# Seven 128-row slots of a routed feed-forward layer: own entry lists read ahead, rows four deep, transposes two slots ahead

**Profiler page.** How to read it: one execution, slowest core, us unless ns; L and a number is a source line. 1 busy time by engine, 2 the same in 40 slices (tenths; PEclk the granted TensorE clock), 3 DMA queues, 4 the chain that set the end, 5 groups by cost and what they waited for, 6 DMA issues and landing times. The chain is left out here.

```text
span 785.6 us, 21529 instructions
## 1 busy us (share of the span) xinstructions
PE 686.1 (87%) x6200; PEld 551.0 (70%) x6201; DVE 563.3 (72%) x1549; ACT 422.1 (54%) x754; POOL 296.9 (38%) x253
## 2 busy tenths in 40 slices
PE   1679887879787988958999999999999999998874
PEld 1256555547464756646888889888888888987663
DVE  5697979778886969788666666667667676675452
ACT  5666566463745555544555555554555545555452
POOL 2032322205050504150355445554455444554231
PEclk9999999989999999999999999999999999999998
DMA  9501260605142342311233233333333333332221
GB/s 290 201 7 50 38 152 28 161 28 147 41 100 89 56 130 58 108 29 42 49 63 56 58 61 64 60 56 58 62 65 60 54 59 61 67 60 44 54 49 21
DMA packets 53895, 57.65 MB, mean 73 GB/s; under 512 B 12916, under 2 KB 48628, under 8 KB 53848
## 3 DMA queue, kind: packets, MB, share of 16 engines
q1 hardware_dynamic: 38168, 38.42, 18.1%
q0 software_dynamic: 15680, 18.69, 14.9%
HBM read 38.53 MB, written 18.55 MB: 73 GB/s over the span
## 5 line engine op out<-in xcount | busy, mean ns | idle before, releaser
L1061 PE MATMUL bank<-W,arena 128*128 (+1 forms) x2304 | 320.2, 276 | 34.7 <-DVE arena L794 32.2
L1049 PE MATMUL bank<-rows,W 128*128 128x256 f16 x2304 | 320.1, 276 | 18.4 <-ACT arena L519 16.8
L1061 PEld LDWEIGHTS bank<-W,arena 128*128 128x128 f16 x2304 | 218.1, 99 | 91.3 <-DVE arena L794 48.5
L1049 PEld LDWEIGHTS bank<-rows,W 128*128 (+1 forms) x2304 | 223.9, 99 | 53.3 <-ACT arena L519 22.1
L450 POOL DMA_INDIRECT out<-arena,slot_add x71 | 120.4, 1696 | 178.5 <-ACT arena L610 168.7
L526 ACT ACTIVATE arena<-bank,par 128x256 f32<-128x256 f32 x256 | 134.0, 559 | 80.4 <-PE bank L1049 72.9
L793 DVE TENSOR_SCALAR arena<-arena,par 128x256 f16<-128x256 f32 x284 | 102.4, 361 | 75.7 <-ACT arena L526 53.2
L794 DVE SCALAR_TENSOR_TENSOR arena<-arena,par 128x256 f16<-128x256 f32 x284 | 138.6, 488 | 10.0
L405 POOL DMA_INDIRECT lists<-entry,place x64 | 80.0, 1250 | 107.5 <-DVE entry L787 90.4
L439 POOL DMA_INDIRECT rows<-xhl_rows,slot_list x71 | 77.6, 1092 | 59.3 <-PE bank L1107 20.1
L526 ACT ACTIVATE arena<-bank,PT 128x256 f32<-128x256 f32 x128 | 69.5, 560 | 40.0 <-PE bank L1049 28.7
(11 more groups left out here) (150 smaller groups left out, 507.3 us busy)
## 6 DMA issues: line engine op xcount, KB each, us to landing
stage<-in_w SPq DMA_DIRECT2D x16, 1024.0 KB, 8.9
b2row<-in_b SPq DMA_DIRECT2D x39, 128.0 KB
arena<-in_x SPq DMA_DIRECT2D x8, 512.0 KB, 9.8
xhl_rows<-W SPq DMA_DIRECT2D x8, 512.0 KB
out<-arena SPq DMA_DIRECT2D x8, 512.0 KB, 2.9
W<-in_w SPq DMA_DIRECT2D x2, 1024.0 KB, 9.4
rows<-xhl_rows,slot_list POOLq DMA_INDIRECT x71
out<-arena,slot_add POOLq DMA_INDIRECT x71
```

The costliest lines, as they stand in the source:

```text
L1049: ins = T.matmul(ps_e[k % RING][:, 0:ROWS], weights(w, wp * HALF + c * H + j * P, P), rhs[:, 2 * xp + c, :], start=n == 0, stop=n == 3 * K ...
L1061: ins = T.matmul(ps_y[u][:, t * D:(t + 1) * D], hhl[i % RING][:, hp, t * P:(t + 1) * P], weights(w, (2 + wp) * HALF + j * D, D), start=(j, ...
```

**Starting point.**

- time, median of 3 runs: 794.11 us (791.99 to 796.04)
- profiled execution, own time: 787.41 us
- span of the profiled execution: 785.6 us
- mean granted TensorE clock: 0.977
- PE busy: 686.1 us (87%)
- DVE busy: 563.3 us (72%)
- ACT busy: 422.1 us (54%)
- POOL busy: 296.9 us (38%)

**Task.**

```python
x = L0_attn_x                                  # (8, 512, 256)
xn = _layernorm(x)
# branch 1: gated linear scan along the sequence
g, v, d = xn @ Wg + bg, xn @ Wv + bv, xn @ Wd + bd
r = linear_scan(sigmoid(g) * tanh(v), 0.001 + 0.998 * sigmoid(d))
# branch 2: every token goes through its best 2 of 8 experts, and all through a shared one
scores = sigmoid(xf @ Wgate.T + bg + bias)     # xf: 4096 x 256
top_scores, top_idx = top_k(scores, 2)
h = gelu(einsum('td,ehd->teh', xf, W1) + b1)   # H = 1024 per expert
eo = einsum('teh,edh->ted', h, W2) + b2
combined = sum over the 2 chosen experts of eo * score
shared = gelu(xf @ Ws1.T + bs1) @ Ws2.T + bs2
out = x + r + shared + combined
```

**Patch.** The lists of the seven small slots get one buffer, `small_list`. SyncE reads all seven after large slots 2 and 3 and before its loop over the later large slots, where before each was read two slots ahead into the shared `slot_list`. Gathered and turned rows of small slots have four buffers, each half the size of a large slot's. The gathers of small slots are issued up to four slots ahead. TensorE transposes the rows of small slot n+2 in slot n, after the third pair of steps; those of slot 33 are turned in the last large slot (31), after its step 6. ScalarE's copy of slot 33's rows stands between slot 31 and slot 32; those of slots 34 to 38 stay after the third gelu of the slot before. VectorE no longer copies a small slot's list, and waits for the earlier scatter just before it writes `y_sb`.

```diff
+DEEP = 4
+        small_list = sb("small_list", [P, SMALL, 2], U32)
+        xg_small, xgT_flat = ([r[:, (i % 2) * 1024 + (i // 2) * 512:(i % 2) * 1024 + (i // 2) * 512 + 512]
+                               for i in range(DEEP)] for r in rows)
...
 # SyncE
             def slot(n, u):
                 a, s = look_up(n)
-                sp.wait_ge(rowsT_ps, n - 1)
-                sp.wait_ge(entries_ok, n - 1)
-                (entries_small if is_small(n) else entries)(a, u)
+                if not is_small(n):
+                    sp.wait_ge(rowsT_ps, n - 1)
+                    sp.wait_ge(entries_ok, n - 1)
+                    entries(a, u)
                 sp.wait_ge(y_ok, S_A + n - 1 + 2)
                 second_bias(s, u)
 
-            with sp.Fori(0, BIG // 2 - 1) as it:
+            for n in range(2, 4):
+                slot(n, n % 2)
+            for n in range(BIG, SLOTS):
+                a, s = look_up(n)
+                sp.dma_start(small_list[:, n - BIG, :], list_dram[bass.ds(a, SROWS), :]).then_inc(small_in, 16)
+            with sp.Fori(0, BIG // 2 - 2) as it:
                 for u in range(2):
-                    slot(it * 2 + 2 + u, u)
+                    slot(it * 2 + 4 + u, u)
             for n in range(BIG, SLOTS):
                 slot(n, n % 2)
...
 # GpSimd
+                if is_small(n):
+                    m = n - BIG
+                    pool.wait_ge(rowsT_ps, BIG - 2 + m % 2 + 1 if m < DEEP else n - DEEP + 1)
+                    if m == 0:
+                        pool.wait_ge(small_in, 16 * SMALL)
+                    pool.indirect_dma_start(
+                        xg_small[m % DEEP], None, xhl_dram,
+                        bass.IndirectOffsetOnAxis(ap=small_list[:, m, 0:1], axis=0)).then_inc(small_rows_in[m % DEEP], 16)
+                    return
...
             for n in range(SLOTS):
-                if n + 2 < SLOTS:
+                if n + 2 < BIG:
                     gather(n + 2)
+                elif n < BIG:
+                    gather(n + 2)
+                    gather(n + 4)
+                elif n + 4 < SLOTS:
+                    gather(n + 4)
...
-                scatter_add(n, first=n == 0)
+                scatter_add(n)
...
 # ScalarE
-                    if k == 2 and not final:
+                    if k == 2 and BIG < n < SLOTS - 1:
                         rows_T(n + 1, 1 - u)
...
             slot(BIG - 1, 1)
+            rows_T(BIG + 1, 1)
             for n in range(BIG, SLOTS):
-                small_slot(n, n % 2, final=n == SLOTS - 1)
+                small_slot(n, n % 2)
...
 # VectorE
+                if is_small(n):
+                    dve.wait_ge(add_out[u], landed(n, u))
                 V.scalar_tensor_tensor(out=chunks(y_sb[u][:, 0:c * D], c), ...)
...
-                    if j == 7:
+                    if j == 7 and not is_small(n + 1):
                         keep_entries(n + 1, 1 - u, first)
...
-                    if k == 3 and not final:
-                        keep_entries(n + 1, 1 - u)
...
 # TensorE
                     if j == 2:
                         row_transposes(n + 1, 1 - u)
+                    if j == 6 and is_small(n + 1):
+                        row_transposes(n + 2, u)
...
-                    if k == 0 and not final:
-                        row_transposes(n + 1, 1 - u)
+                    if k == 2 and n + 2 < SLOTS:
+                        row_transposes(n + 2, u)
```

More of the change, by code:

```diff
@@ L141, in layer @@
         xgT = [rows[1][:, i * 1024:(i + 1) * 1024].rearrange("p (q n) -> p q n", q=4) for i in range(2)]
-        xgT_small = [rows[1][:, i * 1024:i * 1024 + 512].rearrange("p (q n) -> p q n", q=4) for i in range(2)]
+        xg_small, xgT_flat = ([r[:, (i % 2) * 1024 + (i // 2) * 512:(i % 2) * 1024 + (i // 2) * 512 + 512]
+                               for i in range(DEEP)] for r in rows)
+        xgT_small = [r.rearrange("p (q n) -> p q n", q=4) for r in xgT_flat]
         h32 = [arena[:, i * ROWS:(i + 1) * ROWS] for i in range(RING)]
@@ L244, in layer @@
         list_in = [sem(f"list_in{i}") for i in range(2)]
+        small_in = sem("small_in")
         b2_in = [sem(f"b2_in{i}") for i in range(2)]
         rows_in = [sem(f"rows_in{i}") for i in range(2)]
+        small_rows_in = [sem(f"small_rows_in{i}") for i in range(DEEP)]
         add_ok, entries_ok = sem("add_ok"), sem("entries_ok")
@@ L333, in entries @@
                             "(p t) c -> p t c", t=2)).then_inc(list_in[u], 16)
-                    def entries_small(a, u):
-                        sp.dma_start(slot_list[u][:, 0, :], list_dram[bass.ds(a, SROWS), :]).then_inc(list_in[u], 16)
                     def second_bias(s, u):
@@ L430, in _, with gather @@
                     fill_entries(b + 1)
-            def gather(n, first=False):
+            def gather(n):
+                if is_small(n):
[7 more added lines that the diff above has]
+                    return
                 u = n % 2
-                if not first:
+                if n >= 2:
                     pool.wait_ge(rowsT_ps, n - 1)
                 pool.wait_ge(list_in[u], (n - u) * 8 + 16)
-                for t in range(1 if is_small(n) else 2):
+                for t in range(2):
                     pool.indirect_dma_start(
@@ L441, in gather, with scatter_add @@
                         bass.IndirectOffsetOnAxis(ap=slot_list[u][:, t, 0:1], axis=0)).then_inc(rows_in[u], 16)
-            def scatter_add(n, first=False):
+            def scatter_add(n):
                 u = n % 2
                 pool.wait_ge(add_ok, n + 1)
-                if not first:
-                    pool.wait_ge(add_out[1 - u], landed(n + 1, 1 - u) if u == 0 else landed(n + 1, 0))
+                if n:
+                    pool.wait_ge(add_out[1 - u], landed(n + 1, 1 - u))
                 for t in range(1 if is_small(n) else 2):
+                    to = small_list[:, n - BIG, 0:1] if is_small(n) else slot_add[u][:, t, 0:1]
                     pool.indirect_dma_start(
-                        out, bass.IndirectOffsetOnAxis(ap=slot_add[u][:, t, 0:1], axis=0),
+                        out, bass.IndirectOffsetOnAxis(ap=to, axis=0),
                         y_sb[u][:, t * D:(t + 1) * D], None, compute_op=ALU.add).then_inc(add_out[u], 16)
@@ L455, in _ @@
             pool.wait_ge(ev_ps, EVENTS * (SEQS - 1))
-            gather(0, first=True)
-            gather(1, first=True)
+            gather(0)
+            gather(1)
             for n in range(SLOTS):
-                if n + 2 < SLOTS:
+                if n + 2 < BIG:
                     gather(n + 2)
+                elif n < BIG:
[3 more added lines that the diff above has]
+                    gather(n + 4)
                 if n == 0:
                     pool.wait_ge(o_out, 16 * SEQS)
-                scatter_add(n, first=n == 0)
+                scatter_add(n)
             for u in range(2):
@@ L530, in rows_T @@
                 act.wait_ge(rowsT_ps, n + 1)
-                c = 512 if is_small(n) else 1024
-                A(rows[1][:, u * 1024:u * 1024 + c], ps_t16[:, 0:c], ACT.Copy).then_inc(rowsT_ok, 1)
+                if is_small(n):
+                    A(xgT_flat[(n - BIG) % DEEP], ps_t16[:, 0:512], ACT.Copy).then_inc(rowsT_ok, 1)
+                else:
+                    A(rows[1][:, u * 1024:(u + 1) * 1024], ps_t16, ACT.Copy).then_inc(rowsT_ok, 1)
             def gelu_pair(ev, m, k, p):
@@ L609, in weigh @@
                     y = y_sb[u][:, t * D:(t + 1) * D]
-                    ins = A(y, y, ACT.Copy, scale=slot_add[u][:, t, 1:2].bitcast(F32))
+                    by = small_list[:, n - BIG, 1:2] if is_small(n) else slot_add[u][:, t, 1:2]
+                    ins = A(y, y, ACT.Copy, scale=by.bitcast(F32))
                 ins.then_inc(add_ok, 1)
@@ L620, in slot, with small_slot @@
                         rows_T(n + 1, 1 - u)
-            def small_slot(n, u, final=False):
+            def small_slot(n, u):
                 act.wait_ge(par_ok, n + 1)
@@ L1101, in row_transposes @@
                 tiles = 1 if is_small(n) else 2
-                pe.wait_ge(rows_in[u], landed(n, u) + 16 * tiles)
+                if is_small(n):
+                    m = n - BIG
+                    pe.wait_ge(small_rows_in[m % DEEP], m // DEEP * 16 + 16)
+                else:
+                    pe.wait_ge(rows_in[u], (n - u) * 16 + 32)
                 pe.wait_ge(rowsT_ok, n)
+                src = xg_small[(n - BIG) % DEEP].unsqueeze(1) if is_small(n) else xg[u]
                 for q in range(4):
@@ L1106, in row_transposes @@
                         o = (q * tiles + t) * P
-                        ins = T.transpose(ps_t16[:, o:o + P], xg[u][:, t, q * P:(q + 1) * P], ident[:, :])
+                        ins = T.transpose(ps_t16[:, o:o + P], src[:, t, q * P:(q + 1) * P], ident[:, :])
                 ins.then_inc(rowsT_ps, 1)
@@ L1183, in first_layer @@
                 if is_small(n):
```

(2 more changed lines are left out.)

**Forecast.** TensorE was taken to bound the second stage; from 794.1 us, 1 us won in the small slots and 8 us lost at the start of the large slots gave 801 us, range 796.5 to 805.

**Outcome.** Change in run time: +0.89%.

| | before | after |
|---|---|---|
| time, median of 29 runs each | 791.99 us | 797.76 us |
| ratio, 95% interval | | 1.0089 (1.0068 to 1.0110) |
| profiled execution, own time | 787.41 us | 797.34 us |
| span | 785.6 us | 795.5 us |
| PE busy | 686.1 us | 686.9 us |

The account below looks back on a forecast made before the run.

Parts of the forecast that it names:

- The start of the large slots: At slot 4: seven reads delay its list to near 408 us, rows arrive near 415 us, TensorE stands about 8 us.
- the landing: Slot 4's gathered rows arriving after two gathers: an estimated 2 us before TensorE can use them, near 415 us.
- The look-up price: SyncE's burst after slot 3: 1.33 or 2.09 us a look-up, 0.34 us an issue, seven about 12 to 14 us.
- The forecast of 801 us: Whole kernel: 794.1 - 1 + 8 = 801 us, range 796.5 to 805; chance of slower 0.75.
- Paid once, never given back: After slot 4: GpSimd and SyncE catch up in the next slot, but nothing later gives the 8 us back.
- The small slots: Slots 33 to 38: the longest wait mostly goes, later ones lose some 0.2 us each; 1 us won in all.
- the same gelu: Slots 34 to 38: ScalarE's copy stays after the gelu following the previous slot's weighing; only its transpose wait, some 0.2 us, goes.
- the six waits: Small slots: TensorE's waits before the next slot's first pair, 9.4 us in all, the first and longest 2.2 us.
- The other side: SyncE's burst: loads overlap issues, seven reads cost 2.4 us, slot 4's rows arrive near 405 us, only the tail counts: 793 us.

**Why the prediction came out as it did.**

**The main cause was named.** The kernel became 0.89% slower (0.68 to 1.10%), about 7 us, because SyncE does seven look-ups and reads of small lists in one burst just before it should read the list of large slot 4. In the trace slot 4's rows then reach TensorE 6.43 us late, and the time from slot 3's transposes to slot 5's grows by 8.63 us. With only that burst added to the kernel before, the wait was 6.39 us and the time 1.0129 of before (1.0079 to 1.0178). With the whole change but one read in each of seven slots, TensorE had no such wait and the time was 0.9993 of before (0.9971 to 1.0015).

**The start of the large slots, forecast at +8 us: near in total, wrong in its parts.** The forecast added up when slot 4's rows would arrive and took all 8 us as a wait. The wait was 6.43 us. The chain leading to it was shorter in each link: slot 4's list went out 11.5 us later and not 12.6; the first gather followed the list in 2.36 us and not 2.65; and from there to the transposes it took 4.15 us and not 4.5, of which 2 us had been an estimate for the landing, with no row behind it; from the end of the second gather's issue the changed kernel took 1.87 us. The look-up price had been taken from two gaps, 1.33 and 2.09 us, and seven look-ups with their issues put at 12 to 14 us; the dearer gap would give 7 x (2.09 + 0.34) = 17.0 us, so the upper end didn't follow from it. In the burst a look-up and its issue took 1.70 us, 11.9 us for seven, which is the cheaper gap's price (1.33 + 0.34 = 1.67 us).

**The step that was missing** is what the wait does to TensorE. Its granted clock fell from 1.00 to 0.50 in the wait and stayed there for some 4 us of work, which cost 2.2 us more. That the total came near 8 us is luck: the wait was put 1.6 us too long, the half clock was left out, and the two errors nearly cancelled. With one register load left out of each read the wait was 2.52 us, the clock stayed at 1.00 and only some 0.25 us was lost beyond the wait.

**The forecast of 801 us** also started from 794.1 us, the median of three runs. Over 29 runs that kernel's median is 791.99 us, and the changed kernel's is 797.76 us, 3.2 us below the forecast.

**"Paid once, never given back": right.** The distance between slots is again that of before from slot 5 on, and the end of the kernel doesn't absorb it.

**The small slots, forecast at -1 us: not resolved in the times.** The trace fits the reasoning, which no run took apart: the copy of slots 34 to 38 stays behind the same gelu, and five of the six waits remain with 1.2 to 1.7 us each; only the wait in slot 32 went, and a wait of 0.4 us for gathered rows came. From the transposes of slot 32's rows to the end it took 72.36 us before, 72.05 us in the changed kernel, and 71.04 us with the reads spread. The changed kernel's profiled execution had a stretch at half clock in these slots (granted clock 0.50 from 768 to 770 us), and the one with the reads spread had none there (1.00 up to 775 us of its 789.1). So the gain is some 1.3 us in an execution without such a stretch, 0.63 us of it in four small slots: from the transposes of slot 34's rows to those of slot 38's it takes 32.98 us with the reads spread, against 33.61 us before. But the timed ratio with the reads spread, 0.9993, doesn't tell it from nothing. The third trace with the new order, that with one register load left out, also had such a stretch (0.50 from 766 to 769 us) and took 72.11 us; the two traces with the old order had none between 700 and 780 us. Whether the new order makes these stretches more frequent is open: they are two of three traces against none of two.

**The other side, forecast at 793 us, if the register loads had overlapped the issues and each read had cost only its issue of 0.34 us:** it fell. The reads stood 1.70 us apart, and 1.11 us with one of the two loads left out. One register load on SyncE thus takes 0.59 us. The Trainium skill, DMA: Bandwidth & Descriptors, section on latency and other measured facts, lists a floor of about 600 ns for `tensor_load`; if that is the instruction behind these loads, the 0.59 us agree with it. Two loads of 0.59 us and an issue are 1.5 of the 1.70 us.

The change thus paid 8.6 us at slot 4 for some 1.3 us at best in the small slots, and it paid through an engine whose register loads the profile doesn't count as busy.

**What to carry to other kernels.**

Prefetching is work for the engine that issues it, done in order: price each issue with its register loads, and look at whose list or tile stands behind it in the program, and when that is wanted. Put prefetches one at a time where their engine waits anyway, or leave a load out that nothing uses; of a burst, only what exceeds the consumer's slack is lost (here some 5 us of the 11.5 us cost nothing). And count a long wait of TensorE together with the matmuls behind it that run at the lower clock.

**What the runs showed of the hardware.**

- A register load from on-chip memory took SyncE 0.59 us, the difference between two and one in each of seven reads (1.70 against 1.11 us); the 1.70 us hold two such loads (1.18 us) and a DMA issue of 0.34 us one after the other, with no overlap to be seen.
- After a wait of 6.43 us (and of 6.39 us) TensorE's clock stood at 0.50 and cost 2.2 us (1.6 us) of its next work; after one of 2.52 us it stood at 1.00. The length of the last wait alone doesn't tell what the clock does: in the changed kernel's small slots it fell to 0.50 (768 to 770 us) behind a wait of 1.56 us.
